# Edge softmax of a graph attention layer: one tile at a time, or seven tiles together

### Which function is being tuned?

```python
h = jnp.maximum(_layernorm(x, axis=-1), 0.0)          # x: 50000 x 256, float32
q = (h @ Wq + bq).reshape(n, H, C)                    # H = 8 heads of C = 32
k = (h @ Wk + bk).reshape(n, H, C)
v = (h @ Wv + bv).reshape(n, H, C)
e = (edge_attr @ We).reshape(-1, H, C)                # 12500 edges, sorted by dst
k_j = k[src] + e
v_j = v[src] + e
alpha = jnp.sum(q[dst] * k_j, axis=-1) / jnp.sqrt(jnp.float32(C))
amax = jax.ops.segment_max(alpha, dst, num_segments=n)
ex = jnp.exp(alpha - amax[dst])
denom = jax.ops.segment_sum(ex, dst, num_segments=n)
alpha = ex / denom[dst]
out = jax.ops.segment_sum(v_j * alpha[:, :, None], dst, num_segments=n)
return x + out.reshape(n, 256) + h @ Ws + bs
```

### What was edited?

Scores of seven tiles are collected in one array of 128 x 56, transposed once to 56 partitions (tile, head), and the softmax is worked there with four scans a group. Each tile is normalised for itself, as if no segment crossed its edge. The shares att go back by one transpose; values of 14 tiles wait in v_ring, and the weighted sum of a tile follows ten steps behind its projection, by one matmul. What two or more tiles share is put together once at the end: the maxima and sums of the first and last segment of each tile go through DRAM, and one row a tile is scattered over. The carry from tile to tile is gone, with carry_to, fade and the carried multiply. The loop body is 14 tiles long instead of two, with seven passes (the first and the last written out). y is written into x_bs in place of y_out. The diff's core:

```diff
-    LAG = 4
+    GT = 7
+    UNROLL = 2 * GT
+    GROUPS = TILES // GT
+    GH = GT * H
+    BEHIND = GT + 3
+    LAG = BEHIND + 2
     STORED = 2
...
+        def run(eng, body):
+            def unrolled(r):
+                for k in range(UNROLL):
+                    body(r * UNROLL + k, r * GT + k // 2, k % 2, k, r * 2 + k // GT)
+            unrolled(0)
+            with eng.Fori(1, TILES // UNROLL - 1) as r:
+                unrolled(r)
+            unrolled(TILES // UNROLL - 1)
...
+                if not isinstance(n, int) or n >= BEHIND:
+                    next_row(n - BEHIND, u)
+            def next_row(m, u):
+                sp.wait_ge(s_same, m + 1)
+                hold(sp)
+                load_row(m + 2, u)
...
             load_indices(2, 1, 0)
-            run(sp, step, first_peeled=3, last_peeled=2)
+            run(sp, step)
+            for m in range(TILES - BEHIND, TILES - 2):
+                next_row(m, m % 2)
+            sp.wait_ge(s_end_max, GROUPS)
+            sp.wait_ge(s_end_sum, GROUPS)
+            sp.dma_start(ends_table.rearrange("(g a) c -> a g c", a=GH), ends_of[:, :, :]).then_inc(s_ends_out, 16)
+            sp.wait_ge(s_ends_out, 16)
+            by_head = ends_table.rearrange("(t h) c -> h t c", h=H)
+            sp.wait_ge(s_norm, TILES * 3)
+            sp.wait_ge(s_xbs, TILES)
+            sp.wait_ge(s_nodeT, TILES * 2)
+            with nc.allow_non_contiguous_dma(reason="maxima and sums of the tiles' ends by head, once"):
+                sp.dma_start(end_max, by_head[:, :, 0:2]).then_inc(s_ends_in, 16)
+                sp.dma_start(end_sum, by_head[:, :, 2:4]).then_inc(s_ends_in, 16)
+            sp.wait_ge(s_final, TILES)
+            for e, p in enumerate((0, P - 1)):
+                sp.dma_start(end_rows[e], final[p:p + 1, :, :]).then_inc(s_end_rows, 16)
             for u in range(2):
                 sp.wait_ge(s_store[u], 16 * (TILES // 2))
...
-                wait(pool, s_y, n * 2 - 2)
+                wait(pool, s_store[u], i * 16)
                 pool.tensor_tensor(x_bs[u][0:p, 0:j, :], x_in[u][0:p, 0:j, :],
...
-            def carry(m):
-                pool.wait_ge(s_fade, m + 1)
-                wait(pool, s_sums_sb, m)
-                pool.tensor_tensor(carried[:, :, :], sums_sb[:, :, :],
-                                   fade[:, :].unsqueeze(2).to_broadcast([P, H, HD]), ALU.mult)\
-                    .then_inc(s_carried, 1)
...
+            def turned_scores(b):
+                act.wait_ge(s_alphaT, b + 1)
+                if not (isinstance(b, int) and b < 1):
+                    act.wait_ge(s_below, b)
+                act.activation(alphaT[:, :], ps_alphaT, ACT.Copy).then_inc(s_alphaT_sb, 1)
+                act.activation(brk[:, :], breaks[:, bass.ds(b, 1), :].rearrange("a g e -> a (g e)"), ACT.Copy)\
+                    .then_inc(s_brk, 1)
+            def exps(b):
+                act.wait_ge(s_below, b + 1)
+                act.activation(expd[:, :], expd[:, :], ACT.Exp, scale=SCALE).then_inc(s_exp, 1)
+                act.activation(ends_of[:, bass.ds(b, 1), 0:2],
+                               seg_max[:, 0:P:P - 1].unsqueeze(1), ACT.Copy).then_inc(s_end_max, 1)
+            def shares(b, a):
+                act.wait_ge(s_share_T, b + 1)
+                if not (isinstance(b, int) and b < 2):
+                    act.wait_ge(s_weighted, b * GT - GT + 1)
+                act.activation(att[a][:, :], ps_att, ACT.Copy).then_inc(s_att, 1)
+            def end_sums(b):
+                act.wait_ge(s_seg_sum, b + 1)
+                act.activation(ends_of[:, bass.ds(b, 1), 2:4],
+                               seg_sum[:, 0:P:P - 1].unsqueeze(1), ACT.Copy).then_inc(s_end_sum, 1)
...
-                dve.tensor_tensor(y_out[u][0:p, 2 * j:2 * j + count, :],
+                dve.tensor_tensor(x_bs[u][0:p, 2 * j:2 * j + count, :],
                                   ps_y[j][0:p, 0:count * D].rearrange("p (t d) -> p t d", d=D),
                                   x_bs[u][0:p, 2 * j:2 * j + count, :], ALU.add).then_inc(s_y, 1)
...
+            def weigh(m, k):
+                dve.wait_ge(s_v, m + 1)
+                wait(dve, s_sums, m)
+                at = k % GT * H
+                dve.tensor_tensor(head_dim(weighted[:, :]), head_dim(v_ring[:, k, :]),
+                                  att[k // GT][:, at:at + H].unsqueeze(2).to_broadcast([P, H, C]), ALU.mult)\
+                    .then_inc(s_weighted, 1)
+            def add_sums(m):
+                dve.wait_ge(s_sums, m + 1)
+                dve.wait_ge(s_part, m + 1)
+                dve.tensor_tensor(final[:, bass.ds(m, 1), :], final[:, bass.ds(m, 1), :],
+                                  ps_sums.unsqueeze(1), ALU.add).then_inc(s_final, 1)
+            def maxima(b):
+                dve.wait_ge(s_alphaT_sb, b + 1)
+                if not (isinstance(b, int) and b < 1):
+                    dve.wait_ge(s_end_max, b)
+                    dve.wait_ge(s_share_T, b)
+                dve.wait_ge(s_brk, b + 1)
+                dve.tensor_tensor_scan(run_max[:, :], brk[:, 0:P], alphaT[:, :], NEG, ALU.add, ALU.max)\
+                    .then_inc(s_run, 1)
+                dve.tensor_scalar(keep[:, :], brk[:, :], 0.0, None, ALU.is_equal).then_inc(s_keep, 1)
+                dve.wait_ge(s_run, b + 1)
+                dve.tensor_tensor_scan(seg_max[:, ::-1], brk[:, P:0:-1], run_max[:, ::-1], NEG,
                                        ALU.add, ALU.max).then_inc(s_seg, 1)
...
+            def sums_of(b):
+                dve.wait_ge(s_exp, b + 1)
+                dve.wait_ge(s_keep, b + 1)
+                if not (isinstance(b, int) and b < 1):
+                    dve.wait_ge(s_end_sum, b)
+                dve.tensor_tensor_scan(run_sum[:, :], keep[:, 0:P], expd[:, :], 0.0, ALU.mult, ALU.add)\
+                    .then_inc(s_run_sum, 1)
+                dve.wait_ge(s_run_sum, b + 1)
+                dve.tensor_tensor_scan(seg_sum[:, ::-1], keep[:, P:0:-1], run_sum[:, ::-1], 0.0,
+                                       ALU.mult, ALU.max).then_inc(s_seg_sum, 1)
+                dve.wait_ge(s_seg_sum, b + 1)
+                dve.reciprocal(run_sum[:, :], seg_sum[:, :]).then_inc(s_recip, 1)
+                dve.wait_ge(s_recip, b + 1)
+                dve.tensor_tensor(share[:, :], expd[:, :], run_sum[:, :], ALU.mult).then_inc(s_share, 1)
+            def step(n, i, u, k, g):
                 start = isinstance(n, int)
                 last = start and n == TILES - 1
                 back = i if u else i - 1
                 ahead = i + 1 if u else i
-                if not (start and n < 2):
-                    distance(n - 2, u)
+                grouped = not (start and n < GT)
+                behind = not (start and n < BEHIND)
                 if not (start and n < 1):
                     y_add(n - 1, back, 1 - u, 1)
                 if not last:
                     statistics(n + 1, ahead, 1 - u)
                 low_of_node_hT(n, 0)
                 low_of_eT(n)
-                if not (start and n < 2):
-                    weigh(n - 2, u)
+                if behind:
+                    segments(n - BEHIND, i - BEHIND // 2, u)
+                    if k % GT == BEHIND % GT:
+                        dve.wait_ge(s_att, g)
+                    weigh(n - BEHIND, (k - BEHIND) % UNROLL)
                 dve.wait_ge(s_gath[u], i * 48 + 48)
                 dve.wait_ge(s_proj, n * 3 + 1)
                 dve.tensor_tensor(final[:, n, :], ps_qs[:, D:2 * D], x_dst[u], ALU.add)\
                     .then_inc(s_part, 1)
-                if not (start and n < 1):
-                    segments(n - 1, back, 1 - u)
                 query_key(n)
-                values(n, u)
+                values(n, k)
                 low_of_node_hT(n, 1)
                 if not last:
                     shifts(n + 1, 1 - u)
-                if not (start and n < 1):
-                    first_max(n - 1, 1 - u)
-                if not (start and n < 2):
-                    reciprocals(n - 2)
-                if not (start and n < 1):
-                    back_max(n - 1, 1 - u)
-                if not (start and n < 2):
-                    divide(n - 2)
-                if not (start and n < 1):
-                    rise_of(n - 1, 1 - u)
+                if grouped and k % GT == 0:
+                    maxima(g - 1)
+                if grouped and k % GT == 1:
+                    sums_of(g - 1)
                 y_add(n, i, u, 0)
-                scores(n, u)
-                if not (start and n < 2):
-                    add_attn(n - 2)
+                scores(n, k, g)
+                if behind:
+                    add_sums(n - BEHIND)
                 if not last:
                     low_of_hT(n + 1)
...
+            maxima(GROUPS - 1)
+            sums_of(GROUPS - 1)
+            for m in range(TILES - BEHIND, TILES):
+                segments(m, m // 2, m % 2)
+                if m % GT == 0:
```

(100 more changed lines are left out.)

355 lines of the change are left out of this document (191 added, 164 removed).

### What did one profiled run look like?

The page is one execution under the profiler, slowest core; times in us unless marked ns, Lnnn a source line. Parts: engine busy times, 40 slices in busy tenths (PEclk is TensorE's granted clock), DMA queues, the critical chain, the costliest instruction groups (busy, mean ns, idle before and its releaser), DMA issues.

```text
span 1079.7 us, 26875 instructions
## 1 busy us (share of the span) xinstructions
PE 986.6 (91%) x6465; PEld 864.1 (80%) x6465; DVE 979.5 (91%) x2580; ACT 593.0 (55%) x1375; POOL 832.3 (77%) x705
## 2 busy tenths in 40 slices
PE   0799999999999999999999899999999999999993
PEld 0688888888888888888888788888888887888883
DVE  3799999999999999999999899999999998999993
ACT  0656656565565655656556456556565564556551
POOL 3568787888878878778887778787888877887872
PEclk9999999999999999999999999999999999999996
DMA  4245444454544545545454445454454544454431
GB/s 133 96 139 179 152 167 163 155 182 151 181 161 162 188 143 188 157 167 172 156 190 154 150 154 183 146 192 159 168 180 153 189 157 161 147 189 153 174 127 54
DMA packets 90530, 171.95 MB, mean 159 GB/s; under 512 B 26679, under 2 KB 53170, under 8 KB 90520
## 3 DMA queue, kind: packets, MB, share of 16 engines
q1 hardware_dynamic: 71456, 122.82, 33.1%
q0 software_dynamic: 18816, 48.88, 14.8%
q10 hardware_dynamic: 248, 0.14, 0.0%
HBM read 97.85 MB, written 64.20 MB: 150 GB/s over the span
## 4 chain that ended last, share of the span: by engine, by line
DVE 29%; DMA 21%; issue 21%; PE 14%; ACT 6%; SPq 3%; DVEq 3%; POOL 1%; ACTq 1%; POOLq 0%
DMA x_in<-in_x 19%; DVE bn L784 5%; DVE bn L781 4%; DVE weighted L883 3%; DVE eT_low L814 3%; DVE final L909 2%; PE ps_y L1051 2%; ACT normed L611 2%; ACT edge_normed L602 2%; DVE carry_to L836 2%; DVE breaks L840 2%; ACT hT_edge_high L636 2%; SPq L342 2%; DVE y_out L805 2%; PE ps_hT L1037 1%
## 5 line engine op out<-in xcount | busy, mean ns | idle before, releaser
L475 POOL DMA_INDIRECT x_edge<-in_x,rows_now x192 | 203.1, 1058 | 125.1 <-issue 75.4
L507 POOL TENSOR_TENSOR x_bs<-x_in,bs_all 128x1024 f32<-128x1024 f32 x98 | 235.0, 2398 | 5.1 <-issue 2.6
L1051 PE MATMUL ps_y<-w_qs_high,hT_high 128*128 128x256 f32 (+1 forms) x782 | 218.0, 302 | 0.0
L611 ACT ACTIVATE normed<-x_in,shift,rstd 128x256 f32<-128x256 f32 x391 | 211.2, 588 | 0.0
L1051 PE MATMUL ps_y<-w_qs_low,hT_high 128*128 128x256 f32 (+1 forms) x782 | 201.2, 281 | 0.0
L649 ACT ACTIVATE k_sb<-ps_kv 128x256 f32<-128x256 f32 x98 | 37.5, 383 | 249.7 <-PE ps_kv L1094 249.7
L1051 PEld LDWEIGHTS ps_y<-w_qs_high,hT_high 128*128 128x128 f32 (+1 forms) x782 | 148.9, 190 | 13.4 <-issue 0.6
L1056 PE MATMUL ps_y<-w_qs_high,hT_low 128*128 128x256 f32 (+1 forms) x782 | 154.7, 280 | 0.0
L1051 PEld LDWEIGHTS ps_y<-w_qs_low,hT_high 128*128 128x128 f32 (+1 forms) x782 | 148.8, 190 | 0.0
L781 DVE BATCH_NORM_STATS2 bn<-x_in 128x6 f32<-128x512 f32 x196 | 130.0, 705 | 20.4 <-DMA x_in<-in_x 19.6
L463 POOL TENSOR_TENSOR rstd<-var_eps,minus_half 128x6 f32<-128x6 f32 x98 | 134.5, 1373 | 15.6 <-DVE var_eps L788 11.0
(11 more groups left out here) (124 smaller groups left out, 2446.6 us busy)
## 6 DMA issues: line engine op xcount, KB each, us to landing
x_in<-in_x SPq DMA_DIRECT2D x97, 512.0 KB
out_rows<-y_out SPq DMA_DIRECT2D x97, 512.0 KB, 2.7
rows_out<-final SPq DMA_DIRECT2D x92, 128.0 KB, 1.9
dst_row<-dst_table SPq DMA_DIRECT2D x98, 65.0 KB, 3.1
x_edge<-in_x,rows_now POOLq DMA_INDIRECT x192
rows_now<-tile_rows SPq DMA_DIRECT2D x96, 2.0 KB, 2.1
e_in<-in_edge_attr,rows_now POOLq DMA_INDIRECT x96
out_rows<-rows_out,rows_now POOLq DMA_INDIRECT x92, 2.4
```

The costliest lines, as they stand in the source:

```text
L475: pool.indirect_dma_start(out=to, out_offset=None, in_=table[:, :], in_offset=bass.IndirectOffsetOnAxis(ap=rows[:, k:k + 1], axis=0), boun ...
L507: pool.tensor_tensor(x_bs[u][0:p, 0:j, :], x_in[u][0:p, 0:j, :], bs_all[0:p, :].unsqueeze(1).to_broadcast([p, j, D]), ALU.add)\
L611: done = act.activation(normed[u][0:p, j, :], x_in[u][0:p, j, :], ACT.Relu, scale=rstd[u][0:p, 2 + j:3 + j], bias=shift[u][0:p, 2 + j:3 + j])
L1051: pe.matmul(at, hT[j][:, k, c, 0:p], w_qs[part][:, c, D:2 * D], start=c == 0 and part == 0, stop=False)
```

### How fast was the old version?

| | before |
|---|---|
| median of 3 runs | 1081.24 us |
| the profiled execution, its own time | 1081.76 us |
| its span in the profile | 1079.7 us |
| TensorE (PE) busy | 986.6 us, 91% |
| VectorE (DVE) busy | 979.5 us, 91% |
| ScalarE (ACT) busy | 593.0 us, 55% |
| GpSimd (POOL) busy | 832.3 us, 77% |
| GpSimd, mean of x_bs / rstd / x_edge gather / out_rows scatter | 2398 / 1373 / 1058 / 1015 ns |
| VectorE, mean of attn / breaks / rise / recip / below | 388 / 275 / 195 / 167 / 153 ns |
| TensorE weight loads waiting for eT_low of VectorE | 62.5 us, 96 times |

### Faster or slower?

Slower: a run takes 3.2% more time than it did.

The changed kernel takes 1115.43 us, the median of 4 runs (1111.9 to 1116.2), against 1080.99 us before (4 runs): 1.032 times as long, 95% interval 1.028 to 1.035. It became slower by 34 us, where 51 us less had been forecast.

What follows compares the result with a forecast made beforehand. The prediction took GpSimd, at 9.7 us a tile, to become the bound: 1081 - 82 (loop) + 4 (preparation) + 23 (tail) + 4 (code loading) = 1030 us, range 1003 to 1062.

Steps and rivals of the forecast that it cites:

- GpSimd becomes the bound at 9.7 us a step, 82 us less in all.: In the loop: GpSimd's remaining x_bs, rstd, four indirect DMAs and gaps take 9.7 us; 82 us saved on some 96 tiles.
- some 0.85 us that would stay: GpSimd's gap ahead of the first gather in the loop, counted at some 0.85 us within its 9.7 us.
- One tile takes 10.67 us: Length of one loop tile in the kernel before, read between the starts of two x_bs adds.
- a gain of 0.85 us: Expected saving per loop tile, counted on some 96 tiles as 82 us less.
- A step of 9.85 us: Expected loop step: GpSimd's 9.7 us, with two of seven steps burdened by VectorE's group work.
- TensorE's wait of 0.9 us a tile: In the loop before, TensorE was said to wait only some 0.9 us a tile, for VectorE's eT_low.
- VectorE loses 1.85 us a tile and could run at 9.2 us.: In the loop: VectorE sheds about 1.85 us, gains 0.43 of group work a tile, and could run at about 9.2.
- Code loading, say 4 us.: Five repeats of a loop body now 14 tiles long may cost 4 us of code loading.
- About 4 us more of preparation.: Before the loop: preparation was to take about 4 us more.
- The tail grows by some 23 us.: After the loop: ten leftover tiles of about 1.9 us, group work 4.5 and combining about 10 lengthen the end.
- The combining, put at 10 us: In the tail: combining the tile ends by small steps and DMA trips, about 10 us.
- The way it could end slower: GpSimd's loop gaps widen to 10.5 us a tile, tail 35 us: about 1098 us; slower given chance 0.08.

### Why was the prediction wrong?

The outcome first. The changed kernel's span is 34.7 us longer, and its parts are known: the preparation grew by 11.0 us (the first x_bs add starts at 41.41 us, before at 30.37); the end grew by 27.6 us; the loop over a body of 14 tiles costs 20.7 us, half of it at its jumps back (from the first to the last x_bs add the changed kernel takes 1011.7 us, and 991.0 us with all tiles written out); and the steps themselves gave back 1015.7 - 991.0 = 24.7 us. 11.0 + 27.6 + 20.7 - 24.7 = 34.6. The forecast, 1030 us, had 82 us less by the steps and 4, 23 and 4 us more by preparation, end and loading of code: of the 85 us by which it missed, 57 are the steps, 17 the loop, 7 the preparation and 5 the end. The main cause is that the steps gave so little: 105 us of VectorE's busy time and 61 us of TensorE's are gone, but a step falls only from 10.47 to 10.22 us. Moving two operations of VectorE, and removing nothing, brought 34 us at once (from 1.032 to 1.000 of the kernel before; 1115.4 and 1079.4 us), so order and not the amount of work held the step.

- **"GpSimd becomes the bound at 9.7 us a step, 82 us less in all."** This step failed. GpSimd's own work was summed well (8.8 us with the gaps of 0.3 between its DMAs), but the gap ahead of its first gather was taken for some 0.85 us that would stay. It is a wait for VectorE's final, and it grew from 0.94 to 1.33 us on average. That operation stood behind hT_low, eT_low, mask and weigh, all of them behind var_eps, and var_eps could not end while GpSimd's x_bs add ran. Of the 98 var_eps instructions of the changed kernel, 60 last over 0.3 us, and every one of the 60 ended 0.04 us after a GpSimd x_bs add. In the kernel before, 34 ended so behind an x_bs add and 31 behind the carried multiply: the hold was there to be read. So GpSimd waited for an operation that waited for GpSimd, a ring of about 10.3 us, and with all tiles written out 72 of 82 steps run at 10.20 to 10.26 us. With final moved up alone the gap fell to 0.46 us, which opens this ring. The mask `same`, which the change put ahead of final in place of behind it, adds 0.2 us to the ring. The Trainium skill, "SBUF — State Buffer", section "Who interferes with whom", says of GpSimd and a VectorE operation that uses the port pair they share: "Whoever issues first gets the shared pair for the whole instruction", and names tensor_scalar, var_eps's kind, among the operations that can contend. This trace agrees, with 0.87 us in place of 0.17 for an operation that starts under an x_bs add; which ports var_eps used, no row shows.
- **"One tile takes 10.67 us", from which a gain of 0.85 us was counted.** That is one step of the kernel before, read between two x_bs adds; the next is 10.14 us, and the mean of all is 10.47. A step of 9.85 us would have brought 60 us and not 82, so 22 us of the forecast gain were never there; the other 35 us by which the steps missed are these waits in a ring, here and in the next point. TensorE's wait of 0.9 us a tile was misread too: that is all of its idle time (93 us), of which 39.3 us end with eT_low.
- **"VectorE loses 1.85 us a tile and could run at 9.2 us."** The work did go, by about the amount named, but 1.32 us of it had been done while the results of shift went round by ScalarE and TensorE. The trip from shift to hT_edge_low is 2.9 us before and after; VectorE's idle time inside it rose from 0.19 to 1.38 us in one step, and from 0.23 to 1.08 on average. With final moved up alone, GpSimd's ring is open and the kernel still takes 1107.7 us; with shift moved up ahead of qk, v and one hT_low as well it takes 1079.4 us.
- **"Code loading, say 4 us."** Mis-sized: 20.7 us. The 4 us came from no row; the thing to watch was named, a body of 14 tiles repeated five times, but not its price. The kernel before, given the same long body and nothing else, goes from 1080.9 to 1133.8 us. At each of the four jumps back VectorE stops for 2.7 to 3.2 us and TensorE for 2.5 to 3.0 in the changed kernel, and TensorE for 4.8 to 5.3 in the one with the old softmax. In the changed kernel these stops lengthen four steps by 10.6 us in all; the other 9.8 us of the loop's price lie in its ordinary steps, and their cause is not shown. The Trainium skill, "Runtime: NRT & Kernel Launch", section "Instruction fetch mechanics", states that a taken branch to code outside the window held forces a fetch before execution goes on, one reason why full unrolling is preferred. The runs agree: without the jumps the stops are gone and the time is 1095.6 us, though 1.28 MB of code are still loaded. Against the same long body, the grouped softmax is worth 1133.8 - 1115.4 = 18 us in all, its start and tail included.
- **"About 4 us more of preparation."** It is 11.0. VectorE waits 3.8 us for the previous ends of the tiles and 5.2 us for the seven loads by group, and only then prepares the masks for the ends, in the one stream that the first statistics stand in as well.
- **"The tail grows by some 23 us."** 27.6: a tile is 2.27 us, not 1.9, since 1.3 us of it are the wait for a matmul that TensorE cannot start before weigh is done; the rows show no wait for keys. The combining, put at 10 us, takes 12.5 to the last scatter.
- **The way it could end slower** (the grouped chain stalls the others so that GpSimd's steps widen to 10.5 us, code loading on every engine, a tail of 35 us: 1098 us) had the steps' length nearly right, 10.4 us, and the direction. Its reason was not the one found: steps without group work are 10.2 to 10.4 us too. It was given 8 chances in 100; the wait behind GpSimd's gap of 1.15 us in the profile before had not been followed to its source.

What stays open: why the old softmax pays more for the long body (53 us, the steps at the jumps 5.4 to 8.8 us longer) than the grouped one (2.5 to 2.9 us longer), and what lengthens the ordinary steps of the loop. The old softmax's engines carry more instructions for each tile, but no run varied their number alone. Nor was the tail shortened in a run; its share is read from the rows.

### What carries over to other kernels?

When three engines are nearly full and feed each other, follow the ring and not the busy time: for each operation that is to be removed, ask whether its engine would otherwise stand waiting for a trip round the others, and for each gap of the engine that is to be the new bound, what ends it and what that waits for. Work in the shadow of a trip is worth nothing when it is removed (1.32 us a tile here); starting the trip earlier is what gave time back (27 us here, with nothing removed). And price the shape of the loop apart from the arithmetic, by running the old kernel with the new loop: here a body of 14 tiles was paid for at every jump back. And weigh what is paid once against what is gained in each step: with the order mended the steps gave 39.6 us, and the longer preparation and end took 38.0 of them.

### What did the runs show of the hardware?

- A jump back over the long body stops VectorE for 2.7 to 3.2 us and TensorE for 2.5 to 3.0 (4.8 to 5.3 us for TensorE with the old softmax), while the same code in a straight line is loaded without such a stop: steps of 10.23 us with 1.28 MB of code loaded along the way.
- A tensor_scalar of 128x6 on VectorE takes 0.17 us, or until the end of the GpSimd add or multiply that it started under, plus 0.04 us (held so 60 times of 98 in the changed kernel, by x_bs adds of 2.40 us, and 65 times in the kernel before, 31 of them by the carried multiply).
- GpSimd's first gather starts about 1 us after the VectorE operation that it waits for has ended (544.46 to 545.52, and 395.86 to 396.92 us; 0.95 to 1.08 in nearly every step of the changed kernel), though the profile puts this gap down to "issue" in about every second step.
- A reciprocal of 56x128 takes 945 ns, twice a scan of the same shape (407 ns).
